# One channel per tap product on four column groups, a transform without a trip through DRAM, and reordered coefficient, loads and last experts

### Which function is being tuned?

```python
# tokens: x (32,3,96,96) -> 36 patches of 768, layernorm, @ W (768x192) + b, layernorm, class token first: h (32, 37, 192)
# state space layer, on layernorm(h):
dA    = delta * (A_re + 1j * A_im)                       # (192, 64)
coef  = C * (exp(dA) - 1) / A * B
K     = einsum('dn,dnl->dl', coef, exp(dA[..., None] * arange(37)))   # real part is used: 37 taps a channel
h     = h + ifft(fft(u) * fft(K))[:37].real
# experts, on x = layernorm(h): n = 1184 tokens, E = 16, capacity 148
scores = sigmoid(x @ gate_weight.T); topk over the tokens for each expert
out   = (silu(xg @ Wg.T) * (xg @ Wu.T)) @ Wd.T * topk_score           # 148 x 192, hidden 768
h     = h + scatter_add(out) + shared(x)
```

### Which lines change?

The reciprocal and the product behind it move from behind `Wc` to between the first two patch statistics of VectorE. The coefficient's arithmetic moves from GpSimd to VectorE. `Hk` is laid out slot by slot, not channel by channel. A tap product now takes one channel, with 7 weight columns and 6 moving columns, channel block `i` on column group `i` of one bank; the result lies on partitions `32 i` to `32 i + 6`. The DRAM trip is gone: the DFT matrix is laid out by high power and low power, and 2 x 6 x 4 products of 7 rows, the four blocks on four row groups and four banks, add up the spectrum. In the expert loads, gate and up weights of expert e+2 are requested as soon as `gate_up(e)` is done, ahead of the wait for `down(e-1)`. At the end, `down(14)` comes before `gate_up(15)`, which is run in two halves, and `down(15)` is split likewise.

```diff
+    for q in range(KG):
+        for a in range(HIGH):
+            r = q * QG + a
+            for j in range(LOW):
+                k = a * LOW + j
+                if k < L:
+                    w[r, F_KR + j * TP:F_KR + j * TP + NP] = np.tile(cos[k], BT)
+                    w[r, F_KI + j * TP:F_KI + j * TP + NP] = np.tile(-sin[k], BT)
...
-            sp.wait_ge(s["k7_sb"], 3)
-            for i in range(KG):
-                sp.dma_start(k3d[:, i * KN:(i + 1) * KN].rearrange("(a b) g -> a b g", b=LOW),
-                             K7[i * HIGH:(i + 1) * HIGH, i, :, :]).then_inc(s["k_st"], 16)
-            sp.wait_ge(s["k_st"], 16 * KG)
-            sp.dma_start(KL[:, :], k3d).then_inc(ld_k, 16)
...
+            sp.wait_ge(s["gu_done"], 2)
+            sp.dma_start(ring[:, 0, 0:WD], Wexp[2, :, 0:WD]).then_inc(ld_gu[0], 16)
+            with sp.Fori(0, E // 2 - 2) as i:
+                for k in (1, 0):
+                    e = i * 2 + 2 - k
+                    sp.wait_ge(s["gu_done"], i * 4 + 6 - 2 * k)
+                    sp.dma_start(ring[:, k, 0:WD], Wexp[bass.ds(e + 2, 1), :, 0:WD]...).then_inc(ld_gu[k], 16)
+                    sp.wait_ge(s["o_done"], e)
+                    sp.dma_start(ring[:, 1 - k, WD:WLEN], Wexp[bass.ds(e + 1, 1), :, WD:WLEN]...).then_inc(ld_wd[1 - k], 16)
...
-            pool.wait_ge(s["zpow"], 1)
-            own(g_.tensor_tensor(c(2), zr, ones[:, 0:1].to_broadcast([P, D]), ALU.subtract))
-            ...                                                  # seven operations on GpSimd
+            own(v.tensor_tensor(co[:, 6:8, :], VA[:, S_IM:NSLOT, :].to_broadcast([P, 2, D]), ssm[:, 0:2, :],
+                                ALU.mult))
+            for j in range(2):
+                own(v.scalar_tensor_tensor(co[:, 8 + j, :], VA[:, S_RE, :], -1.0, ssm[:, j, :], ALU.add, ALU.mult))
+            own.settle()
+            own(v.tensor_tensor(co[:, 8, :], co[:, 8, :], co[:, 7, :], ALU.add))
+            own(v.tensor_tensor(co[:, 9, :], co[:, 9, :], co[:, 6, :], ALU.subtract))
...
-            for i, b in enumerate(K7_BANK):
-                act.wait_ge(s["k7_ps"], i + 1)
+            act.wait_ge(s["k7_ps"], 1)
+            for i in range(KG):
+                r = slice(i * QG, i * QG + HIGH)
+                a_(K7[r, :, :], bank[6][r, 0:K_COL].rearrange("p (g b) -> p g b", b=LOW),
                    ACT.Copy).then_inc(s["k7_sb"], 1)
...
-            v.tensor_tensor(Hk.rearrange("p g i a -> p a i g"), ig(H1), ig(H2), ALU.add).then_inc(s["HV_done"], 1)
+            v.tensor_tensor(Hk, H1, H2, ALU.add).then_inc(s["HV_done"], 1)
...
             for g in range(KN):
+                for i in range(KG):
+                    d = i * KN + g
+                    mm = t_.matmul(bank[6][i * QG:i * QG + HIGH, g * LOW:(g + 1) * LOW], Hk[:, :, d], VA[:, 0:LOW, d],
+                                   start=True, stop=True, skip_group_check=True)
+            mm.then_inc(s["k7_ps"], 1)
...
             forward(0)
-            pe.wait_ge(ld_k, 16)
-            for i, o in enumerate((F_KR, F_KI)):
-                mm = t_.matmul(bank[6][0:TP, i * D:(i + 1) * D], dft[0:LOW * HIGH, o:o + TP], KL[:, :],
-                               start=True, stop=True)
+            pe.wait_ge(s["k7_sb"], KG)
+            pe.wait_ge(s["z_used"], NT)
+            for k, o in enumerate((F_KR, F_KI)):
+                for j in range(LOW):
+                    for i in range(KG):
+                        r = slice(i * QG, i * QG + HIGH)
+                        c = K_COL + k * KN
+                        mm = t_.matmul(bank[KF_BANK[i]][0:TP, c:c + KN], dft[r, o + j * TP:o + (j + 1) * TP],
+                                       K7[r, :, j], start=(k == 0 and j == 0), stop=(k == 1 and j == LOW - 1),
+                                       skip_group_check=True)
...
-            step(E - 1, 1, 16 * (E // 2), 16 * (E // 2), 0, last=True)
+            pe.wait_ge(s["h_done"], 2 * E - 2)
+            pe.wait_ge(s["ob_done"], 2 * E - 4)
+            down(0, E - 2, 16 * (E // 2))
+            pe.wait_ge(s["xgT_done"], E)
+            pe.wait_ge(ld_gu[1], 16 * (E // 2))
+            gate_up_half(1, 0)
+            gate_up_half(1, 1)
+            pe.wait_ge(ld_wd[1], 16 * (E // 2))
             pe.wait_ge(s["ob_done"], 2 * E - 2)
-            ...
+            pe.wait_ge(s["h_done"], 2 * E - 1)
+            down_rows(1, 0, 3)
+            down_rest(1, 0, 3)
             pe.wait_ge(s["h_done"], 2 * E)
-            down_rows(1, 0, FT).then_inc(s["o_done"], 1)
-            down_rest(1, 0, FT).then_inc(s["o_done"], 1)
+            down_rows(1, 3, FT).then_inc(s["o_done"], 1)
+            down_rest(1, 3, FT).then_inc(s["o_done"], 1)
```

More of the change, by code:

```diff
@@ L83 @@
 C_LEN = C_IOTA + CAP
-F_FR, F_FI, F_GR, F_GI, F_KR, F_KI = (i * TP for i in range(6))
-F_LEN = 6 * TP
+F_FR, F_FI, F_GR, F_GI = (i * TP for i in range(4))
+F_KR, F_KI = 4 * TP, (4 + LOW) * TP
+F_LEN = (4 + 2 * LOW) * TP
+KF_BANK = [4, 5, 7, 6]
+K_COL = KN * LOW
 GC = 32
@@ L152, in constants @@
         w[NP, F_GR + b * L] = 1.0
-        w[0:L, F_KR + b * L:F_KR + (b + 1) * L] = cos
-        w[0:L, F_KI + b * L:F_KI + (b + 1) * L] = -sin
     w[0, F_FR + NP] = 1.0
-    w[0, F_KR + NP] = 1.0
+    for q in range(KG):
[6 more added lines that the diff above has]
+                    w[r, F_KI + j * TP:F_KI + j * TP + NP] = np.tile(-sin[k], BT)
+        w[q * QG, F_KR + NP] = 1.0
     return f, i, w.astype(np.float32)
@@ L183, in vit_kernel @@
         x3d = nc.dram_tensor("x3d", [M, D], F32).ap()
-        k3d = nc.dram_tensor("k3d", [LOW * HIGH, D], F32).ap()
         cst = sb("cst", [P, C_LEN])
@@ L205, in vit_kernel @@
         big = sb("big", [P, 2 * N])
-        K7 = big[0:KG * HIGH, 0:KG * LOW * KN].rearrange("p (i b g) -> p i b g", i=KG, b=LOW)
+        K7 = big[:, 0:K_COL].rearrange("p (g b) -> p g b", b=LOW)
         x3T = big[:, :].rearrange("p (k m) -> p k m", k=2)
@@ L216, in vit_kernel @@
         co = sb("co", [P, 12, D])
-        KL = sb("KL", [LOW * HIGH, D])
         KF = sb("KF", [TP, 3, D])
@@ L269, in vit_kernel @@
         VB = RB[:, NSLOT * D:2 * NSLOT * D].rearrange("p (s d) -> p s d", s=NSLOT)
-        Hk = VB[:, 2 * HIGH:3 * HIGH, :].rearrange("p s d -> p (s d)").rearrange("p (g i a) -> p g i a", g=KN, i=KG)
+        Hk = VB[:, 2 * HIGH:3 * HIGH, :]
         hsT = RB[:, 0:FST * N].rearrange("p (f m) -> p f m", f=FST)
@@ L284, in vit_kernel @@
             ctx.enter_context(nc.psum_tensor(f"bank{i}", [P, 512], F32))[:, :] for i in range(4, 8)]
-        ld_a, ld_c, ld_w, ld_t, ld_ssm, ld_g, ld_sh, ld_f, ld_k = (
-            sem(f"ld_{n}") for n in ("a", "c", "w", "t", "ssm", "g", "sh", "f", "k"))
+        ld_a, ld_c, ld_w, ld_t, ld_ssm, ld_g, ld_sh, ld_f = (
+            sem(f"ld_{n}") for n in ("a", "c", "w", "t", "ssm", "g", "sh", "f"))
         ld_xT = [sem(f"ld_xT{i}") for i in range(len(GROUPS))]
@@ L293, in vit_kernel @@
         v_own, p_own = sem("v_own"), sem("p_own")
-        names = """pool_const ww_ps csum_done wc dim_done theta_done E_done frac_done sin_done zpow co_done
-            HV_done bp_done k7_ps k7_sb k_st kf_ps kf_done stats1 rs1 mean_done ssq_done z_done z_used mv2_done rs2 n2_done mv3_done rs3 u_done
+        names = """pool_const ww_ps csum_done wc dim_done theta_done E_done frac_done sin_done co_done
+            HV_done bp_done k7_ps k7_sb kf_ps kf_done stats1 rs1 mean_done ssq_done z_done z_used mv2_done rs2 n2_done mv3_done rs3 u_done
             f_ps pr_done yf_done y_ps y_used mv4_done rs4 x3_done x3T_ps x3T_out
@@ L309, in vit_kernel @@
         Zb = lambda t: bank[t // 2][0:TP, (t % 2) * D:(t % 2 + 1) * D]
-        K7_BANK = [6, 7, 3]
         Jb = bank[6][:, 0:1]
@@ L368, in _ @@
                              h[c:e, NT - 1, :]).then_inc(s["base_st"], 16)
[L369 to L373, removed]
-                        "o p w -> (o p) w")).then_inc(ld_gu[k], 16)
-                    sp.wait_ge(s["o_done"], i * 2 + k + 1)
-                    sp.dma_start(ring[:, k, WD:WLEN], Wexp[bass.ds(i * 2 + k + 2, 1), :, WD:WLEN].rearrange(
-                        "o p w -> (o p) w")).then_inc(ld_wd[k], 16)
+            sp.wait_ge(s["gu_done"], 2)
[4 more added lines that the diff above has]
+                    sp.wait_ge(s["gu_done"], i * 4 + 6 - 2 * k)
+                    sp.dma_start(ring[:, k, 0:WD], Wexp[bass.ds(e + 2, 1), :, 0:WD].rearrange(
+                        "o p w -> (o p) w")).then_inc(ld_gu[k], 16)
+                    sp.wait_ge(s["o_done"], e)
+                    sp.dma_start(ring[:, 1 - k, WD:WLEN], Wexp[bass.ds(e + 1, 1), :, WD:WLEN].rearrange(
+                        "o p w -> (o p) w")).then_inc(ld_wd[1 - k], 16)
+            sp.wait_ge(s["gu_done"], 2 * (E - 2))
+            sp.dma_start(ring[:, 1, 0:WD], Wexp[E - 1, :, 0:WD]).then_inc(ld_gu[1], 16)
+            for e in (E - 3, E - 2):
+                sp.wait_ge(s["o_done"], e)
```

(93 more changed lines are left out.)

### What does the profiler show before the change?

The page is one execution under the profiler, slowest core; times in us unless marked ns, Lnnn a source line. Parts: engine busy times, 40 slices in busy tenths (PEclk is TensorE's granted clock), DMA queues, the critical chain, the costliest instruction groups (busy, mean ns, idle before and its releaser), DMA issues.

```text
span 286.5 us, 7358 instructions
## 1 busy us (share of the span) xinstructions
PE 240.0 (84%) x3077; PEld 191.9 (67%) x3077; DVE 143.7 (50%) x354; ACT 98.3 (34%) x239; POOL 143.1 (50%) x155
## 2 busy tenths in 40 slices
PE   0499944398868999798999999999999999999830
PEld 0499944243434445786888898799888888888730
DVE  1599979979872888574444335322122121122210
ACT  2788931751367334000232322322133232133210
POOL 4222680547971444427318765465554665552461
PEclk9999995558999999799999999999999999999995
DMA  7999675000111000023428766676666886656411
GB/s 220 323 332 357 240 285 211 5 5 0 49 48 39 0 0 0 2 60 101 116 84 279 262 202 213 183 273 234 191 207 220 271 271 222 212 171 228 96 19 16
DMA packets 17548, 44.72 MB, mean 156 GB/s; under 512 B 3018, under 2 KB 11332, under 8 KB 15476
## 3 DMA queue, kind: packets, MB, share of 16 engines
q1 hardware_dynamic: 12468, 40.08, 40.2%
q0 software_dynamic: 4352, 3.64, 7.4%
q10 hardware_dynamic: 704, 0.67, 0.9%
HBM read 40.67 MB, written 3.71 MB: 155 GB/s over the span
## 4 chain that ended last, share of the span: by engine, by line
PE 64%; DVE 13%; POOL 9%; issue 5%; DMA 3%; ACT 2%; POOLq 1%; SPq 0%; DVEq 0%
PE bank L1207 11%; PE fw L1187 10%; PE fw L1195 9%; PE fw L1189 8%; PE bank L1176 5%; DMA Wr<-in_W 3%; PE bank L1216 3%; PE fw L1083 2%; PE fw L1081 2%; PE fw L1082 2%; DVE RB L767 2%; PE bank L1133 2%; PE bank L966 1%; PE bank L1093 1%; POOL rs L398 1%
## 5 line engine op out<-in xcount | busy, mean ns | idle before, releaser
L506 POOL DMA_INDIRECT out<-co,idn x32 | 48.3, 1510 | 54.1 <-DVE co L929 33.3
L921 DVE TENSOR_TENSOR conv<-conv,fw 128x444 f32<-128x444 f32 x32 | 19.8, 617 | 60.1 <-ACT conv L645 58.1
L497 POOL DMA_INDIRECT co<-x3d,idm x32 | 37.4, 1168 | 23.2 <-DVE scs L904 9.2
L1187 PE MATMUL fw<-conv,ring 128*128 128x148 f32 x192 | 41.3, 297 | 3.0 <-issue 1.9
L1189 PE MATMUL fw<-conv,ring 128*128 128x148 f32 x192 | 39.9, 289 | 0.0
L645 ACT ACTIVATE conv<-fw 128x444 f32<-128x444 f32 x32 | 17.3, 540 | 61.6 <-PE fw L1197 61.6
L1207 PE MATMUL bank<-ring,conv 128*32 128x192 f32 x768 | 34.6, 328 | 1.3 <-DVE co L929 1.3
L1187 PEld LDWEIGHTS fw<-conv,ring 128*128 128x128 f32 x192 | 30.1, 190 | 4.8 <-issue 2.9
L398 POOL TENSOR_TENSOR rs<-ve,half 112x4 f32<-112x4 f32 (+3 forms) x14 | 15.2, 1087 | 31.5 <-DVE ve L719 17.1
L1189 PEld LDWEIGHTS fw<-conv,ring 128*128 128x128 f32 x192 | 30.3, 190 | 0.0
L1207 PEld LDWEIGHTS bank<-ring,conv 128*32 128x32 f32 x768 | 23.8, 110 | 6.9 <-DVE co L929 1.5
(11 more groups left out here) (188 smaller groups left out, 435.3 us busy)
## 6 DMA issues: line engine op xcount, KB each, us to landing
ring<-in_Wexp SPq DMA_DIRECT2D x16, 1152.0 KB
ring<-in_Wexp SPq DMA_DIRECT2D x16, 576.0 KB, 3.9
RA<-in_xT SPq DMA_DIRECT2D x2, 1344.0 KB, 15.5
ring<-in_xtok SPq DMA_DIRECT2D x2, 672.0 KB, 8.6
ring<-in_xtok SPq DMA_DIRECT2D x1, 1344.0 KB, 17.3
RA<-in_xT SPq DMA_DIRECT2D x1, 1008.0 KB, 18.6
wsh<-in_Wsh SPq DMA_DIRECT2D x1, 864.0 KB, 15.0
x3d<-u SPq DMA_DIRECT2D x5, 168.0 KB, 2.1
```

What stands on the lines that cost most here:

```text
L497: g_.indirect_dma_start(out=xg[0:n, e % 2, hf, :], out_offset=None, in_=x3d, in_offset=row_list(idm[0:n, e, hf:hf + 1])).then_inc(gath[e % ...
L506: g_.indirect_dma_start(out=out_rows, out_offset=row_list(idn[0:n, e, hf:hf + 1]), in_=ob[0:n, e % 2, hf, :], in_offset=None, compute_op=A ...
L921: v.tensor_tensor(hT[:, k, 3 * hf:3 * hf + 3, :].rearrange("p f c -> p (f c)"), sg[:, hf, :], bank[2 * hf + 1][:, 0:3 * CAP], ALU.mult).th ...
L1187: t_.matmul(G[:, c], w[:, WG + a:WG + a + P], xgT[:, k, 0, :], start=(f % 3 == 0), stop=False, skip_group_check=True)
```

### How fast was the old version?

| | before |
|---|---|
| median of the timed runs | 289.43 us |
| the profiled execution, its span | 288.27 us, 286.5 us |
| PE / DVE / ACT / POOL busy | 240.0 / 143.7 / 98.3 / 143.1 us |
| DMA | 44.72 MB, mean 156 GB/s |
| `Hk` complete, first tap product | 46.85, 46.90 us |
| `KF` complete, first product with it | 61.28, 61.31 us |
| one expert in the loop | about 8.4 us |

### What did the forecast say?

The prediction took the front to be bound by a chain over VectorE to the taps, then the forward transforms. Front +1.5, expert loads -1.7 and last experts -3.4 gave -3.6 us: 286.0 us, range 282.3 to 290.8.

### Faster or slower?

Slower: a run takes 1.6% more time than it did.

The changed kernel took 292.69 us (median of 6 runs, 291.77 to 294.06), against 289.62 us for the kernel before in the same rounds (287.31 to 291.76). The ratio is 1.0158, with a 95% interval from 1.0120 to 1.0197: slower, though by less than 2%, where 286.0 us was forecast. The two medians lie 3.07 us apart, and the ratio is worth 4.6 us. The ratios in this document leave out executions that took over 1.5% longer than the fastest of the same kernel; medians and ranges count them all. The profiled execution took 292.82 us with a span of 290.9 us, 4.4 us more than the 286.5 us of before.

What follows compares the result with a forecast made beforehand.

Steps and rivals of the forecast that it cites:

- The taps start 2.2 us sooner: Front, VectorE chain: reciprocal and product off it, coefficient about even, denser sum of halves; taps start about 2.2 us sooner.
- The taps take 5.8 to 11.5 us, likeliest near 8: Front, tap products: 384 instructions instead of 96, at 15 to 30 ns each, take 5.8 to 11.5 us, likeliest near 8.
- The row for the pace: Profile row used for the taps: nearest small products on four column groups, 48 in 0.51 us, 11 ns each, full clock.
- The trip through DRAM can't be banked: Front, taps to transform: store and reload lie under TensorE's 4.54 us wait for the tokens, so no gain counted.
- The four copies stand ahead of ScalarE's normalisations, some 1.7 us: Front, after the taps: four copies wait for the last tap, ahead of normalisations that hold up forward(0); some 1.7 us.
- The transform and its copies cost 2.5 us more: Front, transform: 48 products and five copies cost perhaps 2.5 us more than the two products before.
- The front ends 1.5 us later: Whole front: ends about 1.5 us later than before, between 2 us sooner and 7 us later.
- The short stops in the expert loop are late weights, worth 1.7 us: Expert loop: TensorE's stops of 0.68, 0.39 and two near 0.4 us are late-requested weights; earlier requests save some 1.7 us.
- The order of the last experts is worth 3.4 us: Kernel end: down(14) ahead of gate_up(15) gets scatter 14 out of the way; last output near 274.2, 3.4 us saved.
- a way to 293 us: Strongest counter-case: taps at 30 ns, 48 products serial at half clock; +9 us front, 5 gained behind; slower given 0.16.

### Why was the prediction wrong?

**The main cause.** The kernel became slower because the new taps make TensorE run out of instructions. With one channel in a product there are 384 pairs of a matmul instruction and its weight load where there were 96. A pair runs in 9 ns, but instructions arrive in pieces of 256, one piece in 3.5 to 4.0 us, and TensorE stood still for 3.00 and 2.25 us in the middle of the taps, which took 8.89 us where they had taken 4.67. With two channels in a product, half as many instructions and more work in each, both stops were gone and the first product with the spectrum came 4.25 us earlier; that kernel, which leaves out the copies of half of the channels' taps, took 288.98 us, 0.9951 of the kernel before, against 1.0158. With every product done twice there were three more pieces and three more stops, and the taps took 20.89 us. With the expert weights kept away from the taps, both stops stayed (2.43 and 2.52 us). The clock did not make the difference: it was at 1.2 GHz in the taps before the change and after it, and it came back some 8 us later after the change, but from the first product with the spectrum to the token search 30.19 us became 30.20. The Trainium skill, page "Runtime: NRT & Kernel Launch", section "Instruction fetch mechanics", states that the engines' instruction memory is a FIFO refilled in blocks of 16 KiB, 256 instructions. The pieces of 128 pairs and the 16 KB reads agree. That section of the Trainium skill also calls the cost of crossing a block mostly hidden; here it was 2.2 to 3.5 us a block, as a block ran off in 1.2 us.

**The second cause.** The transform by 48 products took 4.71 us where two products had taken 1.56, and from its start to the first product with the spectrum it was 3.51 us more. With taps and transform both put back as they were, and all the rest of the change in place, the kernel took 286.35 us against 290.83 for the kernel before in the same rounds, and that first product came at 60.42 us instead of 66.55. Of these 6.13 us the kernel with two channels in a product recovers 4.25, and 1.88 stay with it.

Point by point:

- *The taps start 2.2 us sooner.* They started 2.56 us sooner, but not for the reason given. Moving the reciprocal off the chain brought nothing: VectorE then waited 1.32 us for the third load of patches, and went on 0.3 us later than before. That the coefficient on VectorE costs what the wait for GpSimd had cost was right (1.75 us for 1.69), and so was 1 us less for the sum of the halves (2.61 to 1.56). The rest came from what the forecast did not have: three multiplications fell from 5.65 to 3.69 us once GpSimd no longer ran beside them. That the number came near was luck.
- *The taps take 5.8 to 11.5 us, likeliest near 8.* They took 8.89 us, near in size by luck and wrong in what it is: the price was taken as 15 to 30 ns a pair, and it is 9 ns a pair and 5.25 us of stops, a term that the forecast put at nothing. The row for the pace, 48 pairs in 0.51 us at full clock, is the part of them that the chain shows; the timeline has 0.69 us for them, 14 ns each. What no row was asked for is whether 768 instructions can be delivered at such a pace.
- *The trip through DRAM can't be banked.* Right, with nothing to spare: before the change the weight load for the products with the DFT matrix waited for the reload until 58.91 us, and forward(0) ran until 58.99 us. TensorE waited 4.54 us for the tokens behind the taps before, and 4.62 us after.
- *The four copies stand ahead of ScalarE's normalisations, some 1.7 us.* The copies took 1.68 us, but they cost 0.07 us. Before the change ScalarE had one copy of 0.81 us left behind the last tap, and then stood 0.99 us waiting for GpSimd's statistics; after it that wait was gone.
- *The transform and its copies cost 2.5 us more.* They cost 3.51. The term was mis-sized by 1 us: the 96 pairs took 49 ns each at 1.2 GHz.
- *The front ends 1.5 us later.* It ended 5.24 us later. This is the first of the two steps that failed. Its own terms, 2.2 sooner, 3.3 for the taps at 8 us, 1.7 for the copies and 2.5 for the transform, add up to 5.3, and without the copies to 3.6; nothing in the prediction brings them down to 1.5. That 5.3 comes so near is luck again: the stops made the taps dearer and the copies cost nothing.
- *The short stops in the expert loop are late weights, worth 1.7 us.* Those near 0.4 us were not: stops of 0.39 to 0.41 us came every second expert in the changed kernel as well, once in a round of the loop, with the weights requested earlier. Only the stop of 0.68 us went, and the loop became 0.67 us shorter (0.7 to 1.0 us in the other traces with the new requests). That this one was a late weight was not tested, and neither was what the others are.
- *The order of the last experts is worth 3.4 us.* This is the second step that failed. It was worth 0.65 us by the trace, and with the old order put back alone the stretch from down(13) to the end grew by 0.36 us. The forecast ran down(14) straight behind down(13). But both write the same bank, and without gate_up(15) in between down(14) stood 1.50 us until the outputs of expert 13 were read. The two halves of the last gate_up also took 5.3 us, where the whole one had taken 5.0 before. And the forecast took the scatter of expert 14 as out of the way, where it waited for that of 13 to land and held up that of 15 in turn (started at 270.07, 275.39 and 281.93 us). The scatter of 14 landed at 281.38 us, and the outputs of expert 15 were there at 281.16 us, so neither the stop nor the landings alone held the end: without only one of them next to nothing would have been gained, by an estimate from these two times.

So the sum of +1.5 - 1.7 - 3.4 us became +5.24 - 0.67 - 0.65 us, with 0.47 us in a stretch that the change does not touch. Of the 8.0 us between forecast and trace 3.7 lie in the front, 2.75 in the order of the last experts and 1.0 in the loads. The stretch not touched, from the token search to the first down, took 54.2 to 56.8 us in the traces of this document; why was not examined. The prediction also named a way to 293 us, with +9 us in front and 5 us gained behind. The measured 292.69 us lies there, but did not come that way: it was 5.2 us in front and 1.3 us gained behind.

### What carries over to other kernels?

Before a product is cut into smaller ones, count instructions and not only columns: a straight run of small products needs its instructions delivered, here 256 in 3.5 to 4.0 us, or 27 to 31 ns for a matmul instruction with its weight load, though TensorE ran them at 9 ns. A dense run of 192 such pairs went through without a stop here, and of 384 the first 194; a longer run is better made of fewer and wider products. And when work is moved ahead of other work at the end of a kernel, ask first which wait the old order was covering, and whether the last step waits for a landing that the new order leaves where it was.

### What did the runs show of the hardware that was not expected?

- A piece of "issue" time inside one line, with equal counts between its stops (128, 128, 128, 128 pairs), is the mark of instructions that have not arrived. The queue "instruction" in the DMA view shows one read of 16 KB for each piece.
- On four column groups a pair with 7 weight columns and 6 moving ones took 9.1 ns (194 in 1.77 us, granted clock 0.50), and one with 14 and 12 took 9.4 ns (192 in 1.80 us, granted clock 1.00 up to 44.5 us and 0.58 behind).
- On four row groups, pairs with 112 weight columns and 48 moving ones took 49 ns each going round the groups and 167 ns each staying in one (and in one PSUM bank). The Trainium skill, page "TensorE: Matmul & The Clock Gate", section "Part 3: Packing small matmuls", says that a weight load overlaps running products only when the row group differs; the 3.4 times here agree with it. In that section the Trainium skill has a measured 3.07 for four row tiles with 512 moving columns, which is near. The order of such loops matters: with the row group as the innermost index the same 48 products took 4.71 us, with it as the outermost 16.00 us.
- VectorE's three multiplications of the powers took 5.65 us while GpSimd computed beside them, and 3.69 us without. In the timeline of the kernel before, then of the kernel after:

```profile
33.11 5.65 DVE L783 TENSOR_TENSOR RB<-RB,RA 128x960 f32<-128x960 f32 x3
...
44.24 2.61 DVE L794 TENSOR_TENSOR RB<-RB 128x1344 f32<-128x1344 f32 x1
```

```profile
22.76 3.78 DVE L701 BATCH_NORM_STATS2 st<-ring 112x6 f32<-112x384 f32 x8 [1.32 <-DMA ring<-in_xtok]
...
35.22 3.69 DVE L796 TENSOR_TENSOR RB<-RB,RA 128x960 f32<-128x960 f32 x3
...
42.73 1.56 DVE L806 TENSOR_TENSOR RB<-RB 128x1344 f32<-128x1344 f32 x1
```

L783 and L796 are the same multiplications; that GpSimd makes the difference was not isolated in a run. L794 and L806 are the same sum, written with a stride before and densely after. The wait of 1.32 us at L701 is where the reciprocal's gain went.
